# Two MoE routers: the logits matmuls turned round, router weights held and tokens streamed on four strips of the array

## The chip, the cores and the metric

One core of a Trainium2 chip runs the whole kernel in one launch. The metric is the device time of that core in microseconds (us), as the median of several runs. The kernel uses TensorE (matmuls and transposes, which write to PSUM), VectorE, ScalarE, GpSimd, and SyncE, which issues most of the DMAs.

## The reference

The model is a tower of two layers over 2 x 1024 tokens of width 192. Layer 0 is an embedding, attention with 12 heads and a mixture of 8 experts, one for each token. Layer 1 is a small state-space block, and then a block with attention, a dense MLP and a mixture of 4 experts, two for each token. What matters here is how tokens find their experts:

```python
# layer 0
logits = xt @ Ws + bs                     # (2048, 192) @ (192, 8)
probs = jax.nn.softmax(logits, axis=-1)
routes = jnp.argmax(probs, axis=-1)
prob_max = jnp.max(probs, axis=-1)
...
# layer 1
xm = _ln(x, ln2_g, ln2_b)
logits = xm @ gate_w.T + gate_b           # (2048, 192) @ (192, 4)
topv, topi = jax.lax.top_k(logits, TOPK)  # TOPK = 2
gates = jax.nn.softmax(topv, axis=-1)
```

## The kernel before, in words

The 2048 tokens are 16 blocks (NB) of 128, in 4 groups (NG) of 512 (G). The residual stream H lies in SBUF with tokens on the partitions. The program is a list of phases; within a phase each engine has its own instruction stream, and semaphores order them against each other. The phases around the change are, in each layer, a normalisation (`ln`), the router (`router`) and the experts (`experts`).

The normalisation: VectorE scales each block (line 372), TensorE transposes it (line 395) so that the features lie on the partitions, and ScalarE copies each of the 8 half groups (4 groups x 2 chunks of features) out of PSUM into XN (line 383, in the second layer line 385 with gain and bias). Each copy raises the semaphore ln_done. The second chunk of features covers features 64 to 191, and the weights of its first 64 rows are zero, as those features are in the first chunk.

The router: for each block TensorE holds the 128 tokens as the stationary operand and streams the router's 8 or 4 columns of weights (line 785), two chunks summed in PSUM, so that the logits come out with tokens on the partitions: 16 blocks side by side in one bank. VectorE waits for the semaphore logits (line 819), adds the bias (line 821), and picks the largest logits (line 812). TensorE then counts with two matmuls (lines 788, 789), and VectorE works out in a long serial chain, each instruction waiting for the one before, in which slot each token goes (lines 837 to 875). A one-hot matmul (line 793) turns slots back into tokens. The semaphore tokens_ready (line 875) lets GpSimd gather the tokens of the first expert tiles by indirect DMA (line 956) from XROWS, a copy of the normalised tokens in memory that SyncE stored in the router's phase (line 896). SyncE fetches the weights of the first experts as soon as it knows them (line 871). The experts then run tile by tile, 256 tokens a tile: transposes (line 989), up (lines 999, 1001), Gelu (line 1049), down (line 1011), bias (line 1070).

In the attention TensorE multiplies the probabilities by the values in a layout of four strips (line 557): the stationary operand has 32 columns (VW), and four matmuls write to partitions 0 to 31, 32 to 63, 64 to 95 and 96 to 127 of one PSUM bank:

```python
for j in range(4):
    last = pe.matmul(PS[VW * j:VW * (j + 1), 7, 0:S // 4], VS[:, s, kb, :], PR[:, x % 8, j * (S // 4):(j + 1) * (S // 4)],
                     start=kb == 0, stop=kb == 7)
```

Of the kernel before, what the change touches and what calls it, by code (L numbers as in the profile page):

```python
# [5 lines left out]
F32 = mybir.dt.float32  # L6
# [3 lines left out]
ALU = mybir.AluOpType  # L10
# [3 lines left out]
P = 128  # L14
B, S, D = 2, 1024, 192
T = B * S
DC, DH = 2, 96
D2 = D - P
G = 512
NG = T // G  # L20
NB = T // P
# [3 lines left out]
VW = 32  # L25
# [4 lines left out]
E0, E1 = 8, 4  # L30
# [9 lines left out]
for _n in ("bv0", "bv1"):  # L40
# [8 lines left out]


RECURRING = [
    "counted", "slot_onehot", "slots_placed", "tokens_ready", "rows_stored", "y_loaded0", "y_loaded1", "y_loaded2", "y_loaded3", "combined",
    "tile_experts", "xt_evac", "tile_turned", "y_evac", "bo_added", "cxT_ready", "cx_turned", "k_taken", "max_whole", "exp_router", "kq_0", "kq_1", "kq_2", "kq_3", "ln_done", "ln_dve", "ln_root", "ln_scaled", "ln_turned",
    "ln_var", "logits", "max_part", "max_parts", "max_split", "max_turned", "mlp_added",
    "mlp_b2_added", "mlp_down", "mlp_gelu", "mlp_up", "mlp_w0", "mlp_w1", "mlp_v0", "mlp_v1", "mrow_0", "mrow_1", "mrow_2",
# [19 lines left out]
def build(nc, A, out):  # L75
    ctx = ExitStack()
    with ctx:
        def sb(name, shape, dt):
            return ctx.enter_context(nc.sbuf_tensor(name, shape, dt))
# [3 lines left out]
        def sem(name):  # L83
            if name not in sems:
                sems[name] = ctx.enter_context(nc.semaphore(name))
            return sems[name]
# [17 lines left out]
        PS = ctx.enter_context(nc.psum_tensor("PS", [P, 8, 512], F32))  # L104
        H = sb("H", [P, NB, D], F32)
        XN = sb("XN", [P, DC, T], F32)
        c96 = sb("c96", [DH, N96], F32)
        c128 = sb("c128", [P, N128], F32)
        rows = sb("rows", [P, NROW], F32)
        ident = sb("ident", [P, P], F32)  # L110
# [2 lines left out]
        wqkv = [sb(f"wqkv{l}", [P, DC, 2 * D], F32) for l in range(2)]  # L113
        wv = [sb(f"wv{l}", [P, DC, D], F32) for l in range(2)]
        wo = [sb(f"wo{l}", [DH, DC, D], F32) for l in range(2)]
        wr = [sb(f"wr{l}", [P, DC, E], F32) for l, E in enumerate((E0, E1))]
        upper = sb("upper", [P, P], F32)
        ones = sb("ones", [P, P], F32)
        smask = sb("smask", [P, 2, P], F32)
# [15 lines left out]
        def at(shape, dt, reset=None):  # L135

            if reset is not None:
                cur[0] = reset
            n = 1
            for s in shape[1:]:  # L140
                n *= s
            words = n if dt in (F32, I32) else (n + 1) // 2
            o = cur[0]
            cur[0] += words
            assert cur[0] <= ARENA, (cur[0], ARENA)
            v = arena[0:shape[0], o:o + words]
            if dt != F32:
                v = v.bitcast(dt)
            if len(shape) > 2:
                names = "abcdef"[:len(shape) - 1]  # L150
                v = v.rearrange(f"p ({' '.join(names)}) -> p {' '.join(names)}", **{k: s for k, s in zip(names, shape[1:])})
            return v
# [34 lines left out]
        W2s = at([P, 2, FC, D], F32)  # L187
        B1s = at([P, 2, FC], F32)
        HT = at([P, 2, FC, G], F32)
        LG = at([P, NB, E0], F32)  # L190
        L2 = at([P, NB, E0], F32)
        EX = at([P, NB, E0], F32)
# [586 lines left out]

        def router_pe(pe, l, n):  # L780
            E = (E0, E1)[l]
            for b in range(NB):
                pe.wait_ge(sem("ln_done"), DC * (b // 4 + 1))
                for k in range(DC):
                    last = pe.matmul(PS[:, 0, b * E:(b + 1) * E], XN[:, k, b * P:(b + 1) * P], wr[l][:, k, :], start=k == 0, stop=k == 1)  # L785
            last.then_inc(sem("logits"), 1)
            pe.wait_ge(sem("shifted"), 1)
            pe.matmul(PS[:, 1, 0:P], upper[:, :], SELF[:, :], start=True, stop=True)
            pe.matmul(PS[:, 2, 0:P], ones[:, :], SELF[:, :], start=True, stop=True).then_inc(sem("counted"), 1)
            KB, w = TOPK[l] * NB, 4 * NT[l]  # L790
            for n in range(KB):
                pe.wait_ge(sem("slot_onehot"), n + 1)
                last = pe.matmul(PS[:, 7, 0:w], OLO[:, n, :], RHS[:, w * n:w * (n + 1)], start=n == 0, stop=n == KB - 1)
            last.then_inc(sem("slots_placed"), 1)
# [8 lines left out]
        def router_dve(v, l):  # L803
            E, K = (E0, E1)[l], TOPK[l]
            KB = K * NB
            c = Chain(v, sem("router_dve"))
            lg, l2, ex = (x[:, :, 0:E] for x in (LG, L2, EX))
            sel = SELF[:, :].rearrange("p (k b e) -> p k b e", k=K, e=E)
# [3 lines left out]
            def largest(m, out_sel):  # L812
                c(v.tensor_reduce(m, lg, AX, ALU.max))
                c(v.tensor_tensor(out_sel, lg, wide(m), ALU.is_equal))
                c(v.tensor_tensor(out_sel, out_sel, rank, ALU.mult))
                c(v.tensor_reduce(t3[:, :], out_sel, AX, ALU.max))
                c(v.tensor_tensor(out_sel, rank, wide(t3[:, :]), ALU.is_equal))

            v.wait_ge(sem("logits"), 1)
            o = ROW["bs"] if l == 0 else ROW["gb"]  # L820
            c(v.tensor_tensor(lg, PS[:, 0, 0:NB * E].rearrange("p (b e) -> p b e", e=E),
                              rows[:, o:o + E].unsqueeze(1).broadcast_to([P, NB, E]), ALU.add))
            largest(t1[:, :], sel[:, 0])
            if l == 0:
                c(v.tensor_tensor(l2, lg, wide(t1[:, :]), ALU.subtract))
# [24 lines left out]
            nt, w = NT[l], 2 * NT[l]  # L850
# [130 lines left out]
        def moe_pe(pe, l):  # L981
# [21 lines left out]
            def down(i, x):  # L1003
# [5 lines left out]
                for r in range(2):  # L1009
                    for f in range(FC):  # L1010
                        last = pe.matmul(PS[:, 7, r * D:(r + 1) * D], HT[:, s, f, r * P:(r + 1) * P], W2s[:, s, f, :], start=f == 0, stop=f == FC - 1)  # L1011
                    last.then_inc(sem("mlp_down"), 1)
# [15 lines left out]
        def moe_act(act, l, gain=None, bias=None):  # L1028
# [14 lines left out]
            def gelu(i, x):  # L1043
# [3 lines left out]
                for f in range(FC):  # L1047
                    act.wait_ge(sem("mlp_up"), 12 * i + 6 * x + f + 1)
                    act.activation(HT[:, s, f, 0:R], PS[:, 1 + f, 0:R], ACT.Gelu, bias=B1s[:, s, f:f + 1])\  # L1049
                       .then_inc(sem("mlp_gelu"), 1)  # L1050
# [55 lines left out]
        def mlp_pe(pe):  # L1106
# [12 lines left out]
            def down(g):  # L1119
                pe.wait_ge(sem("x_evac"), NG * DC)  # L1120
                pe.wait_ge(sem("mlp_gelu"), FC * (g + 1))
                for q in range(4):
# [3 lines left out]
                    for f in range(FC):  # L1126
                        last = pe.matmul(PS[:, 4 + q, 0:D], HT[:, g % 2, f, q * P:(q + 1) * P], W2s[:, 0, f, :],  # L1127
                                         start=f == 0, stop=f == FC - 1)
# [9 lines left out]
        def mlp_act(act):  # L1138
            for g in range(NG):
                if g >= 2:  # L1140
                    act.wait_ge(sem("mlp_down"), 4 * (g - 1))
                for f in range(FC):
                    n = FC * g + f
                    act.wait_ge(sem("mlp_up"), n + 1)
                    act.activation(HT[:, g % 2, f, :], PS[:, n % 4, :], ACT.Gelu, bias=B1s[:, 0, f:f + 1]).then_inc(sem("mlp_gelu"), 1)

# [217 lines left out]
        def router(l, n):  # L1364
            return dict(pe=lambda e: router_pe(e, l, n), act=lambda e: router_act(e, l), dve=lambda e: router_dve(e, l),
                        sp=lambda e: router_sp(e, l))
# [154 lines left out]
```

## Time and profile before

| | us |
|---|---|
| median of 3 runs | 1381.85 (1380.23 to 1382.64) |
| the profiled execution | 1384.11 |
| its span, first to last instruction | 1382.3 |
| TensorE busy in it | 1160.3 (84%) |
| VectorE busy | 758.6 (55%) |
| ScalarE busy | 648.0 (47%) |
| GpSimd busy | 268.5 (19%) |

The mean granted clock of TensorE was 0.921 of full speed. In the views of the trace PE is TensorE, PEld its weight loads (which overlap its matmuls), DVE is VectorE, ACT is ScalarE, POOL is GpSimd and SP is SyncE; SPq are DMAs that SyncE issued. An f32 matmul of the source leaves two records, a transpose leaves one. "L785" is line 785 of the kernel. A shape such as 128*32 128x256 reads: 128 rows by 32 columns of the array, 256 streamed columns.

### The profile page before, as it was taken

To read this page: it belongs to the slowest core of one execution; us is meant where nothing else is said; L and a number is where in the kernel's file an instruction comes from. 1 tells how busy PE (TensorE), PEld (TensorE's weight loads), DVE (VectorE), ACT (ScalarE), POOL (GpSimd) and SP (SyncE) were. 2 spreads that over 40 slices of the span, in tenths; PEclk is the share of its full clock that TensorE was granted. 3 is DMA by queue.
4 is the path that set the end of the run, shared out by engine and by line. 5 is a ranking of instruction groups with operands and counts; after the bars stand their busy time and mean duration, and the time that the engine had idled before them with its cause. 6 is when DMAs were issued, how large, how long until landed. Compare 5 with 4: busy or idle time off the path is not lost. (4 is left out here: it accounts for less than half of the span.)

```text
span 1382.3 us, 23105 instructions
## 1 busy us (share of the span) xinstructions
PE 1160.3 (84%) x7632; PEld 674.2 (49%) x7632; DVE 758.6 (55%) x1683; ACT 648.0 (47%) x951; POOL 268.5 (19%) x460
## 2 busy tenths in 40 slices
PE   3789999999983999667458999999999986599993
PEld 2353333333382888631225333333336665488882
DVE  2689999999543000137468999999961135100003
ACT  3546666666730333136045666666674221233330
POOL 4331110011002344210022301111001000344431
PEclk9999999999975999978579999999999995699997
DMA  7122222222012566400113222222201011466665
GB/s 103 13 35 36 37 35 35 30 29 35 2 46 97 154 188 194 131 10 18 51 46 47 36 33 30 33 35 35 35 2 35 0 46 46 123 196 192 193 187 169
DMA packets 63253, 96.63 MB, mean 70 GB/s; under 512 B 21132, under 2 KB 41236, under 8 KB 62932
## 3 DMA queue, kind: packets, MB, share of 16 engines
q1 hardware_dynamic: 55972, 81.32, 25.9%
q0 software_dynamic: 7040, 13.90, 3.7%
q8 instruction: 35, 0.57, 0.2%
q10 hardware_dynamic: 176, 0.59, 0.2%
q14 instruction: 30, 0.25, 0.1%
HBM read 63.36 MB, written 13.24 MB: 55 GB/s over the span
## 5 line engine op out<-in xcount | busy, mean ns | idle before, releaser
L683 DVE TENSOR_REDUCE arena<-PS 128x1 f32<-128x512 f32 x768 | 488.3, 684 | 41.6 <-PE PS L535 41.3
L622 ACT ACTIVATE arena<-PS 128x1024 f32<-128x1024 f32 x384 | 372.0, 1021 | 144.2 <-PE PS L545 143.7
L535 PE MATMUL PS<-arena 96*128 96x512 bf16 x768 | 269.8, 384 | 29.1 <-DVE arena L683 20.9
L545 PE MATMUL PS<-arena 99*128 99x512 bf16 x768 | 228.2, 380 | 4.5 <-DMA arena<-arena 1.8
L557 PE MATMUL PS<-arena 128*32 128x256 f32 x3072 | 205.6, 385 | 0.3 <-ACT arena L622 0.3
L1070 DVE TENSOR_TENSOR arena<-PS,arena 128x384 f32<-128x384 f32 x34 | 19.0, 558 | 305.8 <-PE PS L1011 305.8
L535 PEld LDWEIGHTS PS<-arena 96*128 96x128 bf16 x768 | 74.0, 97 | 191.3 <-DVE arena L683 101.1
L1011 PE MATMUL PS<-arena 128*128 128x192 f32 x816 | 141.6, 331 | 1.6 <-DVE arena L1070 1.6
L1011 PEld LDWEIGHTS PS<-arena 128*128 128x128 f32 x816 | 131.7, 190 | 12.8 <-issue 12.8
L557 PEld LDWEIGHTS PS<-arena 128*32 128x32 f32 x3072 | 80.1, 109 | 106.1 <-issue 55.3
L1049 ACT ACTIVATE arena<-PS,arena 128x256 f32<-128x256 f32 x204 | 78.0, 481 | 86.4 <-PE PS L1001 86.4
L545 PEld LDWEIGHTS PS<-arena 99*128 99x128 bf16 x768 | 69.3, 98 | 87.5 <-issue 15.0
L956 POOL DMA_INDIRECT arena<-xrows,arena x68 | 69.0, 1015 | 209.9 <-DVE arena L875 179.4
L645 POOL TENSOR_TENSOR arena<-arena,ones 128x8 bf16<-128x8 f32 x48 | 9.7, 202 | 481.1 <-DVE arena L688 481.1
L963 POOL DMA_INDIRECT yrows<-arena x68 | 67.2, 988 | 165.9 <-DVE arena L1070 155.6
L999 PE MATMUL PS<-arena 128*128 128x256 f32 x408 | 97.0, 389 | 0.0
L999 PEld LDWEIGHTS PS<-arena 128*128 128x128 f32 x408 | 77.5, 197 | 9.7
L395 PE MATMUL PS<-ident,arena 128*128 128x128 f32 x160 | 30.8, 377 | 58.0 <-DVE arena L372 58.0
L1039 ACT ACTIVATE arena<-PS,c 128x256 f32<-128x256 f32 x38 | 19.4, 562 | 84.4 <-PE PS L989 84.4
L395 PEld LDWEIGHTS PS<-ident,arena 128*128 128x128 f32 x160 | 28.3, 197 | 61.3 <-issue 32.8
L1001 PE MATMUL PS<-arena 64*128 64x256 f32 x408 | 53.2, 394 | 0.0
L989 PE MATMUL PS<-ident,arena 128*128 128x128 f32 x136 | 22.8, 294 | 27.8 <-DMA arena<-xrows,arena 26.3
(169 smaller groups left out, 1086.2 us busy)
## 6 DMA issues: line engine op xcount, KB each, us to landing
arena<-in_moe_w SPq DMA_DIRECT2D x68, 576.0 KB, 4.2
arena<-arena SPq DMA_DIRECT2D x96, 96.0 KB, 2.7
arena<-arena SPq DMA_DIRECT2D x96, 64.0 KB, 2.7
arena<-yrows SPq DMA_DIRECT2D x12, 384.0 KB, 5.4
arena<-in_moe_b SPq DMA_DIRECT2D x34, 96.0 KB
arena<-arena SPq DMA_DIRECT2D x96, 32.0 KB, 2.3
arena<-arena SPq DMA_DIRECT2D x192, 1.5 KB
xrows<-arena SPq DMA_DIRECT2D x2, 1536.0 KB, 6.6
```

What stands on the lines that cost most here:

```text
L395: last = pe.transpose(PS[:, j, q * P:(q + 1) * P], XT[:, b, both(k)], ident[:, :])
L535: pe.matmul(PS[:, bank, :], KQ[1][s][0:KA, qb * P:(qb + 1) * P], KQ[0][s][0:KA, half * 512:(half + 1) * 512], start=True, stop=True).then_ ...
L545: last = pe.matmul(PS[:, 2 + 2 * (x % 2) + half, :], KQ[0][s][:, kb * P:(kb + 1) * P], KQ[1][s][:, half * 512:(half + 1) * 512], start=Tru ...
L557: last = pe.matmul(PS[VW * j:VW * (j + 1), 7, 0:S // 4], VS[:, s, kb, :], PR[:, x % 8, j * (S // 4):(j + 1) * (S // 4)], start=kb == 0, st ...
L622: act.activation(PR[:, x % 8, :].rearrange("p (a b) -> p a b", a=2), PS[:, 2 + 2 * (x % 2):4 + 2 * (x % 2), :], ACT.Exp, scale=HD ** -0.5) ...
L683: v.tensor_reduce(MH[:, s, qb, half:half + 1], PS[:, sq_slot(x, half)[0], :], AX, ALU.max).then_inc(sem("max_part"), 1)
L956: pool.indirect_dma_start(XIN[:, j % 2, r, :], None, XROWS[l], bass.IndirectOffsetOnAxis(ap=TOK[:, c:c + 1], axis=0))\
L963: pool.indirect_dma_start(YROWS[l], bass.IndirectOffsetOnAxis(ap=DEST[:, c:c + 1], axis=0), YB[:, j % 2, r, :], None)\
L999: pe.matmul(PS[:, 1 + f, 0:R], W1s[:, s, f * P:(f + 1) * P], XTT[:, s, f % 2, :], start=True, stop=False)
L1001: pe.matmul(PS[:, 1 + f, 0:R], w1_rest(s, f), rest(XTT[:, s, 1 - f % 2, :], f % 2), start=False, stop=True).then_inc(sem("mlp_up"), 1)
L1011: last = pe.matmul(PS[:, 7, r * D:(r + 1) * D], HT[:, s, f, r * P:(r + 1) * P], W2s[:, s, f, :], start=f == 0, stop=f == FC - 1)
L1049: act.activation(HT[:, s, f, 0:R], PS[:, 1 + f, 0:R], ACT.Gelu, bias=B1s[:, s, f:f + 1])\
```

## The change

The router's weights become the stationary operand, padded with zeros from 8 or 4 columns to 32, and the tokens are streamed, 512 at a time. The four groups of tokens go to the four strips of the array and come out on 32 partitions each of one PSUM bank. VectorE copies the bank to SBUF in two halves (LT), TensorE transposes it in four pieces into another bank, and VectorE adds the bias from there, reading with a stride. TensorE now waits for all eight evictions of the normalisation before its first logits matmul. Two semaphores are new.

```diff
-        wr = [sb(f"wr{l}", [P, DC, E], F32) for l, E in enumerate((E0, E1))]
+        wr = [sb(f"wr{l}", [P, DC, VW], F32) for l in range(2)]
...
+        LT = at([P, G], F32)
...
         def router_pe(pe, l, n):
             E = (E0, E1)[l]
-            for b in range(NB):
-                pe.wait_ge(sem("ln_done"), DC * (b // 4 + 1))
-                for k in range(DC):
-                    last = pe.matmul(PS[:, 0, b * E:(b + 1) * E], XN[:, k, b * P:(b + 1) * P], wr[l][:, k, :], start=k == 0, stop=k == 1)
+            pe.wait_ge(sem("ln_done"), NG * DC)
+            for k in range(DC):
+                for g in range(NG):
+                    last = pe.matmul(PS[VW * g:VW * (g + 1), 0, :], wr[l][:, k, :], XN[:, k, g * G:(g + 1) * G], start=k == 0, stop=k == 1)
             last.then_inc(sem("logits"), 1)
+            for q in range(4):
+                if q % 2 == 0:
+                    pe.wait_ge(sem("logits_evac"), q // 2 + 1)
+                last = pe.transpose(PS[:, 3, q * P:(q + 1) * P], LT[:, q * P:(q + 1) * P], ident[:, :])
+            last.then_inc(sem("logits_turned"), 1)
             pe.wait_ge(sem("shifted"), 1)
...
             v.wait_ge(sem("logits"), 1)
+            for q in range(2):
+                v.tensor_copy(LT[:, 2 * q * P:2 * (q + 1) * P], PS[:, 0, 2 * q * P:2 * (q + 1) * P]).then_inc(sem("logits_evac"), 1)
+            v.wait_ge(sem("logits_turned"), 1)
             o = ROW["bs"] if l == 0 else ROW["gb"]
-            c(v.tensor_tensor(lg, PS[:, 0, 0:NB * E].rearrange("p (b e) -> p b e", e=E),
-                              rows[:, o:o + E].unsqueeze(1).broadcast_to([P, NB, E]), ALU.add))
+            c(v.tensor_tensor(lg.rearrange("p (g q) e -> p g q e", q=4),
+                              PS[:, 3, :].rearrange("p (q g e) -> p g q e", q=4, e=VW)[:, :, :, 0:E],
+                              rows[:, o:o + E].unsqueeze(1).unsqueeze(1).broadcast_to([P, NG, 4, E]), ALU.add))
...
-    arrays["wr0"] = padded(w["L0_ffn_Ws"])
-    arrays["wr1"] = padded(w["L1_ffn_gate_w"].T)
+    for l, a in enumerate((w["L0_ffn_Ws"], w["L1_ffn_gate_w"].T)):
+        arrays[f"wr{l}"] = padded(np.concatenate([a, np.zeros((D, VW - a.shape[1]), np.float32)], 1))
```

## Rows read from the trace of the kernel before

**Rows 1.** The page, busy time of TensorE: us, share of the span, instructions.

```profile
PE 1160.3 (84%) x7632; PEld 674.2 (49%) x7632; DVE 758.6 (55%) x1683; ACT 648.0 (47%) x951; POOL 268.5 (19%) x460
```

**Rows 2.** The chain that ended last, in order of time: start, length, piece.

```profile
1142.67 11.99 PE PS L785 x64
```

**Rows 3.** Timeline of the first router: start us, us, engine, line, operation.

```profile
398.28 6.57 PE L395 MATMUL PS<-ident,arena 128*128 128x128 f32 x32 [5.11 <-DVE arena L372]
...
402.50 0.42 SPq L896 DMA_DIRECT2D xrows<-arena  x1
...
403.83 1.70 ACT L383 ACTIVATE XN<-PS 128x512 f32<-128x512 f32 x3 [0.26 <-PE PS L395]
...
404.95 11.58 PE L785 MATMUL PS<-wr,XN 128*128 128x8 f32 x64
...
416.57 0.29 DVE L821 TENSOR_TENSOR arena<-PS,rows 128x128 f32<-128x128 f32 x1 [14.09 <-PE PS L785]
...
418.91 0.80 PE L788 MATMUL PS<-arena,upper 128*128 128x128 f32 x2 [2.38 <-DVEq L830]
...
431.90 0.18 DVE L875 TENSOR_SCALAR arena<-arena 128x30 int32<-128x30 int32 x1
...
432.87 1.02 POOL L956 DMA_INDIRECT arena<-xrows,arena  x1 [68.70 <-DVE arena L875]
```

**Rows 4.** Timeline of the second router.

```profile
1137.71 6.20 ACT L385 ACTIVATE XN<-PS,c 128x512 f32<-128x512 f32 x8 [2.14 <-PE PS L395]
...
1142.67 11.98 PE L785 MATMUL PS<-wr,XN 128*128 128x4 f32 x64
...
1154.69 0.23 DVE L821 TENSOR_TENSOR arena<-PS,rows 128x64 f32<-128x64 f32 x1 [14.07 <-PE PS L785]
```

**Rows 5.** Line 785 alone, weight loads from 408 us on: min/median/max ns.

```profile
L785 PEld LDWEIGHTS PS<-wr,XN x40: 333/333/334, 407.8 to 416.1; 128*128 128x128 f32 x40
```

**Rows 6.** Stretches: length, busy of PE, PEld, DVE, ACT, POOL, granted clock, DMA.

```profile
404.00:405.00 1.00, 0.89 (x9) 0.66 (x7) 0.00 (x0) 0.98 (x3) 0.00 (x0) 0.99 1.03 326
...
408.00:409.00 1.00, 1.00 (x6) 1.00 (x6) 0.00 (x0) 0.00 (x0) 0.00 (x0) 0.50 0.37 115
...
1144.00:1145.00 1.00, 1.00 (x10) 1.00 (x9) 0.00 (x0) 1.00 (x1) 0.00 (x0) 0.86 1.04 327
1145.00:1146.00 1.00, 1.00 (x7) 1.00 (x6) 0.00 (x0) 0.26 (x1) 0.00 (x0) 0.50 1.04 325
```

**Rows 7.** Timeline of TensorE in the attention, line 557 on four strips.

```profile
205.78 1.07 PE L557 MATMUL PS<-arena 128*32 128x256 f32 x16
...
206.24 0.61 PE L557 MATMUL PS<-arena 128*32 128x256 f32 x8
206.79 0.39 PE L535 MATMUL PS<-arena 96*128 96x512 bf16 x1
```

**Rows 8.** Line 1113, 512 f32 columns: at half clock, full clock, and the chain.

```profile
L1113 PE MATMUL PS<-XN,arena x3: 1030/1062/1062, 1062.8 to 1064.5; 128*128 128x512 f32 x3
...
L1113 PE MATMUL PS<-XN,arena x4: 592/592/697, 1066.9 to 1068.3; 128*128 128x512 f32 x4
...
1069.91 1.91 PE PS L1113 x4
```

**Rows 9.** Lines 306 and 1070, VectorE reading PSUM: min/median/max ns.

```profile
L306 DVE COPY H<-PS x16: 345/358/358, 19.6 to 36.9; 128x192 f32<-128x192 f32 x16
...
L1070 DVE TENSOR_TENSOR arena<-PS,arena x34: 557/558/559, 459.9 to 1359.0; 128x384 f32<-128x384 f32 x34
```

**Rows 10.** Line 395, transposes, 403 to 405 us and 399 to 403 us.

```profile
L395 PE MATMUL PS<-ident,arena x8: 272/273/421, 403.6 to 404.6; 128*128 128x128 f32 x8
...
L395 PE MATMUL PS<-ident,arena x16: 421/421/422, 399.8 to 402.9; 128*128 128x128 f32 x16
```

**Rows 11.** Timeline of TensorE, line 999 in the first two expert tiles.

```profile
445.22 4.33 PE L999 MATMUL PS<-arena 128*128 128x256 f32 x12
...
451.47 2.76 PE L999 MATMUL PS<-arena 128*128 128x256 f32 x12
```

More of the change, by code:

```diff
@@ L51 @@
 RECURRING = [
-    "counted", "slot_onehot", "slots_placed", "tokens_ready", "rows_stored", "y_loaded0", "y_loaded1", "y_loaded2", "y_loaded3", "combined",
+    "counted", "logits_evac", "logits_turned", "slot_onehot", "slots_placed", "tokens_ready", "rows_stored", "y_loaded0", "y_loaded1", "y_loaded2", "y_loaded3", "combined",
     "tile_experts", "xt_evac", "tile_turned", "y_evac", "bo_added", "cxT_ready", "cx_turned", "k_taken", "max_whole", "exp_router", "kq_0", "kq_1", "kq_2", "kq_3", "ln_done", "ln_dve", "ln_root", "ln_scaled", "ln_turned",
```

## The prediction, made before the changed kernel was run

> **What bounds the kernel.** TensorE is busy for 84% of the span [rows 1], so I first asked which of its stretches lie on the chain that ended last. That chain, in order of time, holds the second router's logits (line 785) as one piece of 11.99 us, in which nothing else stands [rows 2]. The timelines of both routers show the same picture. First router: the last normalised group is evicted by ScalarE at 405.53 (403.83 + 1.70), TensorE runs 64 short records of line 785 from 404.95 for 11.58 us, and VectorE, idle until then, starts line 821 at 416.57 [rows 3]. From there a serial VectorE chain runs to line 875 (431.90), which releases GpSimd's gather at 432.87, and TensorE has nothing to do for the experts before that. Second router: eviction ends at 1143.91 (1137.71 + 6.20), logits 11.98 us, line 821 at 1154.69 [rows 4]. So in both places the end of the logits, whatever clock or engine sets it, moves everything behind it one for one.
>
> What sets those 11.6 us is the weight load. Each record streams 8 or 4 columns, but loads 128 columns of tokens, at 333 ns a load in the slow part [rows 5]. The granted clock matters too: 0.99 at 404 to 405 us, 0.50 (the 1.2 GHz level) from 408 on in the first router; 0.86 and then 0.50 from 1145 in the second [rows 6].
>
> **What goes.** Both logits stretches: 32 matmuls each (64 records, as an f32 matmul leaves two). Counted is only the time from TensorE's start to line 821.
>
> **What comes, 1: the start.** Before, the first block waited only for its own group; now TensorE waits for all eight evictions. Starts: 405.53 + 0.03 = 405.56 and 1143.91 + 0.03 = 1143.94, where the old ones were 404.95 and 1142.67 [rows 3, 4]. That delay of 0.6 and 1.3 us is in the sums below.
>
> **2: the matmuls.** 2 chunks x 4 groups = 8 matmuls, 16 records, each streaming 512 f32 columns over 32 weight columns. Line 557 has this very layout in the attention: stationary of 32 columns, four outputs on four strips of one bank, f32, but 256 columns. Its 16 records take 1.07 us together at 0.38 to 0.40 each, so four strips go in one slot of (1.07 - 0.40)/3 = 0.22 us and 16 records are four such slots [rows 7]. In a line, 16 slots would take 3.5 us. For 512 f32 columns line 1113 gives the slot: four records in 1.91 us, last one 0.59, so (1.91 - 0.59)/3 = 0.44 at full clock; at half clock starts are (1064.5 - 1062.8)/2 = 0.85 apart and one lasts 1.06 [rows 8]. Twice the columns take twice the slot, so the stream sets it and I carry the factor of four over. New stretch, four slots: 1.91 us at full clock, 3 x 0.85 + 1.06 = 3.61, with 0.04 for the strips' stagger 3.65, at half.
>
> Which clock? It was full at 404 to 407 after nearly six microseconds of transposes [rows 3, 6], and the first router's matmuls (405.56 to 407.47) fit into that. I take 1.91. In the second router the clock fell at about 1144.7 (0.86 of the slice 1144 to 1145 [rows 6]); by then 0.78 us of the new stretch is done, some 1.0 us of streaming is left, and at half clock that is 1144.7 + 2.0 + 0.2 = 1146.9, a stretch of 2.9 us. Whether the denser stream keeps the clock up is open; both ends are kept.
>
> **3: the copies.** Two VectorE copies of 128x256 f32 out of PSUM. 128x192 takes 358 ns and 128x384 takes 558 [rows 9], about 1.04 ns an element, so 0.43 each. Back to back: 0.86. The first releases transposes 0 and 1, the second transposes 2 and 3.
>
> **4: the transposes.** Only the last pair is exposed: 0.03 + one spacing + one record. At half clock 16 transposes start from 399.8 to 402.9, 0.21 apart, and last 421 ns [rows 10]: 0.66. At full clock one lasts 272 ns [rows 10], and with half the spacing it is 0.03 + 0.11 + 0.27 = 0.41. The first pair is hidden under the second copy. Copies and turn: 1.27 to 1.52 after the matmuls. I take 1.4 for the first router and 1.5 for the second.
>
> Leaving the strips has a price of its own: line 557's last eight records begin at 206.24 and take 0.61, so the last four begin at 206.24 + 0.61 - 0.38 = 206.47, and the next full-width matmul follows at 206.79, 0.32 later instead of 0.22 [rows 7]. That is 0.1 us. It falls here under the wait for the first copy, and entering falls under the wait for the last eviction, so the sum has nothing for it. The Trainium skill, TensorEngine Tiling (Array Packing), section Key Properties, says that a change of tiling mode drains TensorE, which speaks against this change; by that rule with neither switch hidden the gain would be 0.4 us smaller (four switches at the trace's 0.1).
>
> **5: edits at nothing.** Line 821 reads its logits with a stride; the element count is the same (128 or 64), and I take the same duration. The weights grow from 8 and 4 columns to 32, two small loads at the very start, with other loads behind first use; the copy buffer only shifts addresses. SyncE and GpSimd queues lose and gain no instruction. The XROWS store issued at 402.50 leaves the DMA engines in the slice 408 to 409, whose share is 0.37 [rows 6], 23 us before the gather needs it, so it is not next in line. What is next in line is VectorE's own chain.
>
> **Sum.** First router: line 821 at 405.56 + 1.91 + 1.4 = 408.87 instead of 416.57: 7.7 us. Second: 1143.94 + 2.9 + 1.5 = 1148.3 instead of 1154.69: 6.4 us. Together 14.1. Bounds: both at full clock, 7.8 + 7.6 = 15.4; both at half, 405.56 + 3.65 + 1.52 = 410.73 and 1149.11, so 5.8 + 5.6 = 11.4. On top, the counting matmuls (line 788, 0.80 us at half clock [rows 3], and line 789 like it) might meet a clock still up: up to 0.5 us a router more. Against that, the experts' first matmuls run at half clock anyway (12 records of line 999 in 4.33 us, later 2.76 [rows 11]); if the clock's rise falls one such dozen later or earlier, a router moves by up to 1.6 us either way. The profiled execution took 1384.1 for a span of 1382.3, and the median of the runs shown is 1381.85, 2.3 below; the difference of 14.1 is taken off the median: 1367.8.
>
> **Rivals.**
> (a) Strips in a line, full clock: 16 slots of 0.43 are 6.9 + 0.2 us. Line 821 at 405.56 + 7.1 + 1.4 = 414.0 and 1152.4: gain 2.5 + 2.3, 1377. Against it: rows 7. For it: only that 512 columns on four strips are nowhere in this trace. 3%.
> (b) Slower: strips in a line and the clock at half, 16 x 0.854 + 0.2 = 13.9 us, longer than the weight loads that went. Line 821 at 421.0 and 1159.3, 4.4 + 4.7 later: 1391. It decides from a stretch of about 9.5 us on. 3%.
> (c) The gain is taken back: the gather waits for something with its own time, the XROWS store or the expert weights. The store ends 23 us early and the weights are fetched only after VectorE's chain, so they move with it. 1382. 2%.
> (d) The change does as it says, with the clock at half in both: 1370.4. The clock fell while TensorE was busy with line 785 [rows 6], so it can. It is inside the forecast's case (92% in all) and sets its upper end.
>
> **How the numbers follow.** The forecast's case spans 1381.85 - 15.4 to - 11.4, 1366.4 to 1370.4, widened by the clock of the experts' start and the counting matmuls to 1364 to 1372. With its 92% and a little for what lies past its ends, that holds 8 in 10 or better; (a) and (b) lie outside. The runs shown spread by 2.4 us, so about 0.2% is what a measurement tells from no change. Faster 0.95 (forecast and (a)), same 0.02, slower 0.03.
>
> **What would show it.** Line 785's successor: 16 records of 128x512 with 32 columns in about 2 us, 3.7 at half clock, and not 7 or 14. Two copies of 0.43 us, four transposes, line 821 about 3.3 us (first) and 4.4 us (second) after the last eviction. From line 821 to the gather unchanged, 16.3 us in the first router. The expert stretch unchanged within 1.6 us. Wrong would be records of the strips starting one after the other by 0.4 us or more, or a new idle piece of GpSimd or TensorE between line 875 and the first expert matmul.

## The result, and the profile after

| | before | after |
|---|---|---|
| median, us | 1382.24 (1380.23 to 1386.73, 4 runs) | 1369.34 (1363.97 to 1370.55, 4 runs) |
| span of the profiled execution, us | 1382.3 | 1367.4 |
| TensorE busy in it, us | 1160.3 | 1140.8 |

The ratio of after to before is 0.9888, 95% interval 0.9865 to 0.991: 12 to 19 us faster. The prediction said 1367.8 and 1364 to 1372. A second measurement of the same kernel (e1) gave 0.9879, interval 0.986 to 0.9897.

The timeline of the first router after the change, to be read against [rows 3]; line numbers have moved by one to ten (786 is the logits, 827 the copies, 791 the transposes, 830 the bias add, 885 and 966 the old 875 and 956):

```profile
398.25 6.59 PE L396 MATMUL PS<-ident,arena 128*128 128x128 f32 x32 [5.11 <-DVE arena L373]
...
403.81 1.71 ACT L384 ACTIVATE XN<-PS 128x512 f32<-128x512 f32 x3 [0.26 <-PE PS L396]
...
405.58 1.92 PE L786 MATMUL PS<-XN,wr 128*32 128x512 f32 x16 [0.74 <-ACT XN L384]
...
407.57 0.76 DVE L827 COPY arena<-PS 128x256 f32<-128x256 f32 x2 [5.11 <-PE PS L786]
...
408.05 0.77 PE L791 MATMUL PS<-ident,arena 128*128 128x128 f32 x4 [0.55 <-DVE arena L827]
408.85 0.29 DVE L830 TENSOR_TENSOR arena<-PS,rows 128x128 f32<-128x128 f32 x1 [0.53 <-PE PS L791]
...
425.15 1.02 POOL L966 DMA_INDIRECT arena<-xrows,arena  x1 [61.02 <-DVE arena L885]
```

TensorE now sits idle for 0.74 us until the last eviction, then its 16 records take 1.92 us. VectorE waits on them, copies, waits 0.53 us for the last transpose and adds the bias at 408.85, where it was 416.57. From the add to the gather it is 425.15 - 408.85 = 16.30 us, as before (432.87 - 416.57). The second router, against [rows 4]:

```profile
1127.26 6.24 ACT L386 ACTIVATE XN<-PS,c 128x512 f32<-128x512 f32 x8 [2.14 <-PE PS L396]
...
1133.56 1.92 PE L786 MATMUL PS<-XN,wr 128*32 128x512 f32 x16 [1.33 <-ACT XN L386]
...
1136.83 0.22 DVE L830 TENSOR_TENSOR arena<-PS,rows 128x64 f32<-128x64 f32 x1 [0.53 <-PE PS L791]
...
1140.20 0.49 PE L794 MATMUL PS<-arena,upper 128*128 128x128 f32 x2 [3.41 <-DVEq L840]
...
1159.07 4.06 POOL L966 DMA_INDIRECT arena<-xrows,arena  x1 [102.39 <-DVE arena L885]
```

The last eviction ends at 1133.50 and the add starts 3.33 us later; before it was 1154.69 - 1143.91 = 10.78. Line 794, the counting matmul, takes 0.49 us where line 788 took 0.80 in the first router before [rows 3]: the clock is still up. The chain in order of time has the logits as this piece, where [rows 2] has 11.99:

```profile
1133.56 1.97 PE PS L786 x16
```

And the granted clock stayed full through both new stretches and the transposes behind the first, where before it fell within the logits (columns as in rows 6; the granted clock is third from the end):

```profile
408.00:409.00 1.00, 0.77 (x4) 0.40 (x4) 0.47 (x2) 0.00 (x0) 0.00 (x0) 1.00 0.34 109
...
1132.00:1133.00 1.00, 0.22 (x3) 0.00 (x0) 0.00 (x0) 1.00 (x3) 0.00 (x0) 1.00 1.00 327
1133.00:1134.00 1.00, 0.45 (x4) 0.16 (x8) 0.00 (x0) 0.93 (x2) 0.00 (x0) 1.00 1.01 325
1134.00:1135.00 1.00, 1.00 (x16) 0.26 (x8) 0.00 (x0) 0.85 (x1) 0.00 (x0) 1.00 1.02 327
1135.00:1136.00 1.00, 0.48 (x8) 0.00 (x0) 0.45 (x2) 0.00 (x0) 0.00 (x0) 1.00 0.99 320
```

### The profile page after: what moved, and what is told of

Read it like the earlier page. It is cut to its first block and busy times, and to the rows that moved or that the text cites. A ratio compares the mean times of both kernels' runs of the same rounds, so it can differ in the third digit from the quotient of the medians.

```text
span 1367.4 us, 22933 instructions
## 1 busy us (share of the span) xinstructions
PE 1140.8 (83%) x7544; PEld 649.6 (48%) x7544; DVE 759.5 (56%) x1687; ACT 647.8 (47%) x951; POOL 268.5 (20%) x460
```

## The experiments

The theory: the whole gain is the time from the last eviction to the bias add in the two routers, and it rests on two things, weights held instead of tokens, and four strips at once. The runs add a third, the clock, which e2 takes up. One table holds what all profiles say. Each entry is a difference of starts in a timeline, in us: "add" is from the end of the last eviction to the start of the bias add; "router" is from the first transpose of the normalisation to the first gather; "state space" is from the first statistics instruction of its normalisation to that of the next one.

| profile | add 1 | add 2 | router 1 | router 2 | state space | gather 2 to end | span |
|---|---|---|---|---|---|---|---|
| before | 11.04 | 10.78 | 34.59 | 41.02 | 95.77 | 204.84 | 1382.3 |
| e5, before again | 11.22 | 10.78 | 34.58 | 41.04 | 95.55 | 205.04 | 1384.0 |
| e8, layout only | 11.32 | 7.66 | 34.56 | 37.90 | 95.02 | 204.85 | 1381.1 |
| after | 3.33 | 3.33 | 26.90 | 33.10 | 94.33 | 208.32 | 1367.4 |
| e1, after again | 3.33 | 3.33 | 26.75 | 33.39 | 93.98 | 204.84 | 1367.3 |
| e2, full array | 8.51 | 8.51 | 31.48 | 38.76 | 93.98 | 205.83 | 1374.6 |
| e3, first router only | 3.33 | 7.88 | 26.56 | 37.87 | 94.22 | 203.15 | 1365.5 |
| e4, earlier start | 2.84 | 2.66 | 26.24 | 32.21 | 94.55 | 205.41 | 1361.4 |
| e6, second router only | 11.07 | 3.33 | 34.58 | 33.07 | 93.71 | 204.34 | 1372.1 |
| e7, loops swapped | 3.38 | 3.38 | 26.77 | 33.12 | 93.36 | 204.46 | 1365.4 |

The expectations of e5 and e8 give the state-space part of the kernels with the change in either router as 93.7 to 94.3 and 93.1 to 94.3. Counted from the first statistics instruction, as here, these profiles have 93.36 to 94.55.

**e1: the changed kernel again.** No edit.

> The changed kernel once more, for a narrower interval and a second profile. Theory A (the gain lies in the two routers alone, 7.7 and 7.5 us from the last eviction to the bias add): again 1.92 us for the logits records and 3.3 us from the last eviction to the bias add in both routers, ratio 0.988 to 0.990 against before. Rival B (a good part of the gain was the clock's luck elsewhere): the routers repeat, but the median moves by 3 us or more. The expert stretch of layer 1 was 2.3 us longer after the change than before; if that belongs to the change it is there again, if it is the clock's it is elsewhere or gone.

Median 1366.41 (before 1382.36), ratio 0.9879, interval 0.986 to 0.9897. Both routers repeat to the hundredth in "add". The last part, 208.3 us in the first profile after, is 204.84, as before the change; so those 3.5 us were not the change's. Theory A stands. The median moved by 2.9 us from 1369.34, just under the 3 us that rival B asked for; with 4 runs each, that is within the spread of the first four (6.6 us).

**e2: no strips.** The tile of weights is 7 x 32 columns wide with the router's columns in the middle, so that a slice of 128 has them at 32g:

```diff
-                    last = pe.matmul(PS[VW * g:VW * (g + 1), 0, :], wr[l][:, k, :], XN[:, k, g * G:(g + 1) * G], start=k == 0, stop=k == 1)
+                    last = pe.matmul(PS[:, 0, :], wr[l][:, k, VW * (3 - g):VW * (7 - g)], XN[:, k, g * G:(g + 1) * G], start=k == 0 and g == 0, stop=k == 1 and g == 3)
```

> Weights held and tokens streamed as in the change, but each matmul uses all 128 columns of the array, the router's weights standing at columns 32g of a tile of zeros and all four groups summed into one bank, so that the logits land where the strips put them and all that follows is the same. Theory A (four strips share one slot of 0.43 us): 16 records in a line, 16 x 0.43 + 0.16 = 7.0 us instead of 1.92 at full clock, bias add 5.1 us later in each router, 10 us over the changed kernel, about 1379, and still 2 to 3 us under the kernel before. Rival C (turning the operands round is what pays and the strips give little): within 3 us of the changed kernel. On the clock: if it fell in the kernel before because its records streamed only 8 or 4 columns, it stays full through the 7 us here; if it falls some time after the transposes whatever streams, it falls to half in here too and the stretch is 9 to 11 us, the whole kernel 1383 or more.

Ratio 0.9951 (0.9932 to 0.9971), median 1375.54, which is 9.1 over e1 on the same chip. The timeline of its first router, and the granted clock in it:

```profile
406.12 7.13 PE L786 MATMUL PS<-XN,wr 128*128 128x512 f32 x16 [0.74 <-ACT XN L384]
```

```profile
406.00:409.00 3.00, 2.88 (x7) 1.44 (x8) 0.00 (x0) 1.35 (x2) 0.00 (x0) 1.00 1.01 322
409.00:413.00 4.00, 4.00 (x10) 1.52 (x8) 0.00 (x0) 0.00 (x0) 0.00 (x0) 1.00 0.00 1
418.00:419.00 1.00, 0.00 (x0) 0.00 (x0) 0.89 (x4) 0.00 (x0) 0.00 (x0) 0.57 0.00 0
```

The stretch is 7.13 us instead of 1.92, and "add" 8.51 - 3.33 = 5.18 us longer in both routers. So theory A held and rival C fell: of some 16 us in the medians, the form without strips brings about 7 (4 to 9 by its interval) and the strips about 9. In the two "add" columns it is 4.8 and 10.4. The absolute 1379 was some 3 us too high, since it was counted from 1369. The clock stayed at full through all 7.13 us, beyond the place where it fell under the old records of 8 columns.

That matters for what the 7 us are. At full clock the old code's weight loads take 192 ns (the median) and not 333:

```profile
L785 PEld LDWEIGHTS PS<-wr,XN x25: 186/192/338, 1142.7 to 1145.9; 128*128 128x128 f32 x25
```

In all five profiles with old code its records start 0.112 us apart at full clock and 0.213 apart at half, with 8 columns streamed or with 4. So an estimate for all 64 at full clock is 63 x 0.112 + 0.25 = 7.3 us, where e2 takes 7.13, and the old code starts 0.6 to 1.3 us earlier and has nothing to turn back. By this estimate its "add" would be 6.8 and 6.1 us, less than e2's 8.51. So what e2 gains over the kernel before is the clock, which didn't fall under its records; with the clock at full in both, holding the weights without the strips would lose. The strips' part, 8.51 against 3.33, is measured at full clock on both sides. Of the 15.2 us that the change took off the two "add" columns, some 6 would be left if the old code kept the full clock. No run holds the old code at full clock to its end, so the split stays an estimate.

**e3: the first router alone.** Router 0 as after, router 1 as before, by an `if l == 0` on both engines.

> The change in the first router alone, the second as before (with the padded weight tile). Theory A (additive): gain 7.7 us of 15, ratio 0.9945, the second router's records take 11.6 to 12.0 us and its clock falls within them as before. Rival B: a gain of 4 or less, or of 11 or more.

Ratio 0.9918 (0.99 to 0.9935): 11.3 us, not 7.7, and by its own bound that speaks for rival B. The old code in the second router took less time than in the first profile:

```profile
1130.07 9.48 PE L798 MATMUL PS<-wr,XN 128*128 128x4 f32 x64
```

```profile
1130.00:1134.00 4.00, 3.93 (x36) 3.94 (x36) 0.00 (x0) 2.99 (x4) 0.00 (x0) 1.00 1.00 326
1134.00:1135.00 1.00, 1.00 (x11) 1.00 (x10) 0.00 (x0) 0.00 (x0) 0.00 (x0) 0.92 0.53 169
1135.00:1139.00 4.00, 4.00 (x21) 4.00 (x20) 0.00 (x0) 0.00 (x0) 0.00 (x0) 0.50 0.02 4
```

The old code, 9.48 us instead of 11.98 [rows 4], with the weight tile padded to 32 columns as the only difference of this matmul in the source: here the clock fell 4.8 us into the stretch, in the first profile 2.1 us into it (1142.67 to 1144.7 [rows 4, 6]). So the old stretch has no fixed price over these kernels, and the gain of replacing it has none either. It accounts for 3 us of this run's surplus (router 2: 37.87 instead of 41.02). The state-space part gives 1.5 more, which led to e5, e6 and e8.

**e4: start earlier.** The wait is cut in two.

```diff
-            pe.wait_ge(sem("ln_done"), NG * DC)
+            pe.wait_ge(sem("ln_done"), NG * DC - 1)
             for k in range(DC):
                 for g in range(NG):
+                    if k == 1 and g == NG - 1:
+                        pe.wait_ge(sem("ln_done"), NG * DC)
```

> The changed kernel with its first wait cut in two: matmuls start when seven of the eight evictions are done, and only the last one (second chunk, fourth group) waits for the eighth. Theory A: the start moves forward by 0.5 us in the first router and 0.65 in the second and so does the bias add: 2.8 us from the last eviction to the add, 1.1 us off the whole, too little for the ratio to tell. Rival D: the strips can't start apart from each other, and the add stays at 3.3 us after the last eviction.

"add" came to 2.84 and 2.66 where 2.8 was expected; rival D fell. Ratio 0.9864 (0.9843 to 0.9884), median 1362.95. That is the lowest median of all, but its interval overlaps e1's, as was expected of 1.2 us.

**e5: the kernel before again.** No edit.

> The kernel before once more, for a second profile of it. In its first profile the old logits stretches took 11.6 and 12.0 us; in the second router of e3, where that code stood unchanged, they took 9.5, as the clock fell later in them. Theory E (the old stretch depends on where in it the clock falls, so that the gain differs from run to run): stretches between 9.5 and 12 here too, and the state-space part (from its normalisation to the next) between 94 and 96 us. Rival F (the change itself made the state-space part 1.7 us shorter, as it was 93.7 to 94.3 in all five profiles that have it in the first router): 95.5 to 96 here again.

Ratio to the other runs of itself 0.9995 (0.9978 to 1.0013). The stretches were 11.81 and 11.95 us, the state-space part 95.55. Both profiles of this very kernel thus have long stretches in both routers; the short ones, 9.48 in e3 and 9.03 in e8, stand only in kernels with the padded tile. Neither theory is hurt: E allows the values, and F asked for them.

**e6: the second router alone.** As e3 with `if l == 1`.

> The change in the second router alone. Theory A (additive): from the last eviction to the bias add 3.3 us in the second router, 11 (or 9, where the clock falls late) in the first; gain 5 to 7.5 us, ratio 0.9945 to 0.9965; with e3's 0.992 the two make up the 0.988 of the whole change. Rival F (something other than the routers' own time makes up 2 us or more): if it hangs on the change in the first router, the state-space part takes 95.5 us or more here as before.

Ratio 0.9947 (0.9927 to 0.9968), "add 2" 3.33, "add 1" 11.07. The shares of e3 and e6 add up to 0.0082 + 0.0053 = 0.0135 against e1's 0.0121, the same within intervals of 0.002 each: the two routers are additive. The state-space part took 93.71 us although the first router was the old one, so what shortened it isn't the change in the first router.

**e7: loops swapped.** `for g` outside, `for k` inside.

> The changed kernel with its two loops swapped: the group outside, the chunk inside, so that two matmuls of one strip stand next to each other in the program. Theory G (TensorE takes matmuls in the order of the program, and one waits for its own strip, with those behind it): only neighbours on different strips overlap, and the records take from 10 to 13 slots of 0.43 us, 4.5 to 5.6 us instead of 1.92; the bias add is 3 us later in each router, 5 to 6 us over the changed kernel. Rival H (strips have queues of their own, or their loads are drawn ahead far enough): 1.9 to 2.4 us, and no difference.

Theory G fell. The ratio is 0.9914 (0.9883 to 0.9946), median 1370.10, 3.7 over e1's with overlapping intervals, so the ratios can't tell the two orders apart and the profiles have to. The records of its first router (min/median/max ns, first and last start):

```profile
L786 PE MATMUL PS<-XN,wr x16: 592/592/617, 407.5 to 408.8; 128*32 128x512 f32 x16
```

The first starts at 407.5 and the last at 408.8, so all 16 stand in four slots of 0.43 us again; the stretch is 1.95 us instead of 1.92, and "add" 3.38 instead of 3.33, in both routers. The Trainium skill, TensorE: Matmul & The Clock Gate, section Part 3: Packing small matmuls — row/col tiling, says that matmuls keep the order of the program in start and end; by that rule, with two matmuls of a strip next to each other, the stretch would have been some 5 us, an estimate from slots of 0.43 us. The measurement decides: whatever the order in which they start, neighbours on one strip didn't hold up the other strips. The trace doesn't name a record's strip, so how that comes about stays open.

**e8: the layout alone.** The kernel before with the padded weight tiles (the logits matmul reads columns 0 to E of them), the unused buffer LT and the two unused semaphores.

> The kernel before with only what the change adds around its work: the weight tiles padded to 32 columns (8 or 4 of them used), the copy buffer laid out but unused, the two semaphores counted but unused. Both routers compute as before. Rival F, as it now stands (the state-space part took 95.8 and 95.5 us in the two profiles of the kernel before and 93.1 to 94.3 in the seven of kernels that share this layout): 93 to 94.5 us here too, and a ratio of about 0.9985. Theory E (the clock's rises and falls meet that part by chance): anything between 93 and 96, and a ratio of 1.000; a value over 95 would speak against F, one under 94.5 leaves both open.

Ratio 0.999 (0.9972 to 1.0007), state-space part 95.02 us. That is at the 95 over which a value was to speak against theory F, outside F's 93 to 94.5, and yet 0.5 to 0.8 us under the two profiles of the kernel before; and the ratio can't tell 0.9985 from 1. What makes the state-space part 1.0 to 2.4 us shorter in the other seven stays open. Its second router is one more instance of the old code with a late fall of the clock, 9.03 us:

```profile
1144.43 9.03 PE L786 MATMUL PS<-wr,XN 128*128 128x4 f32 x64
```

The two late falls, e3 and e8, are both in the second router of kernels with the padded tile. The padding doesn't change the pace of the records at either clock, and with it the first router's stretches are as long as without (11.61 and 11.92 us). Whether it moves the place of the clock's fall in the second router isn't shown.

## Why the prediction was right, and where a step missed

**What bounds.** Right. All that was taken between last eviction and bias add came off the routers one for one: 7.7 us in "add 1", 7.7 in "router 1" (34.59 - 26.90). What sets the old stretch was told in part: that 8 and 4 streamed columns have the same pace fits weight loads setting it, but the forecast gave them as 333 ns "in the slow part" and put no size on the clock. By the estimate at e2 4.3 to 4.7 us of each long stretch are the clock.

**The start.** 405.56 was forecast, 405.58 measured, 0.06 us after the last eviction and not 0.03.

**The matmuls, first router.** 1.91 forecast from rows 7 and 8, 1.92 measured. e2 isolates the factor of four: 7.13 against 1.92.

**The matmuls, second router.** This step missed. It put the fall of the clock where the old records had it (at 1144.7, a stretch of 2.9 us), but the clock is no property of the place. The stretch was 1.92 us in every profile of the strips (1.95 in e7), in both routers, and the clock was full throughout. "add 2" was 3.33 us where 4.4 was forecast, and 1.0 of that is the stretch, 1.92 for 2.9; so the second router's gain was sized 1.1 us too low, inside the bounds given.

**Copies and turn.** Forecast 0.86 for the two copies and 1.27 to 1.52 in all; measured 0.76 and, from the end of the records to the add, 408.85 - 407.50 = 1.35. The second copy starts before the first one's row ends, which "0.43 each, back to back" didn't have. The turn at full clock, from the end of the copies to the add, took 0.53 where 0.41 was forecast, as the transposes start 0.16 us apart and not 0.11; so two small misses cancel.

**Edits at nothing.** The strided add took 0.29 and 0.22 us, as the plain one did. No wait for the stored rows came up: from the add to the first gather it is 16.30 us in both. Leaving the strips was hidden under the first copy, as forecast: the first transpose starts at 408.05, 0.05 us after the first copy ends (407.57 + 0.43). e2, which has no strips, has the same 0.05 us there (413.78 against 413.73). No run here has a switch exposed on the path.

**Counting matmuls.** "Up to 0.5 us a router" was right for one of them: in the second router of the first profile after, line 794 took 0.49 us; the way from add to gather there is 22.24 us against 22.75. In e1 it is 22.75 again.

**The sum.** The forecast of 14.1 was taken from one profile in which both old stretches were slow. The routers gave 7.7 + 7.9 = 15.6 in the profile after, against that profile of before. Against an execution like e8's or e3's the second one gives 37.90 - 33.10 = 4.8. That the number came so near is in part luck. The routers gave 1.5 us more than forecast and the state-space part, for which it had nothing, 1.4, while the part from the second gather to the end was 3.5 longer in that profile, outside the 1.6 allowed for the expert stretch, and in e1 it was 204.84 again as before the change. The medians, 12.9 and 16.0 us under theirs, stand on either side of 14.1. The forecast had noise in the new stretch and in what follows, but took the old stretch as fixed, and this is the wider one: 9.0 to 12.0 us for the same work, though both profiles of the kernel before itself had 12.0. The measured ratio, 12 to 19 us, holds 14.1.

**Rivals.** (a) and (b), the strips in a line: none; the stretch never took over 1.95 us. e2 shows what (a) would have given: (a)'s 2.5 and 2.3 us are just what its two "add" columns gave, and its median gave 7. (b)'s half clock didn't come in e2's 7.13 us. (c): none, the gathers moved with VectorE's chain.

## What to carry to other kernels

When a few output columns meet many rows, look at which operand pays, and at which clock: here 64 loads of 128 columns cost 11.6 us, of which 4.3 are the clock's fall by the estimate at e2. The same product with the small operand held costs 7.1 with the clock up, no gain by itself by that estimate, and 1.9 on four strips, plus 1.35 to turn the result back. It is the strips that pay for the turn. A term that another line of the same kernel already shows in the same layout can be forecast to some hundredths of a us. And before taking a stretch's time as the gain of removing it, ask whether the clock fell inside it, and work out the time at either clock as the bounds: a second profile of the kernel before (e5) gave 11.95 us again and wouldn't have shown the 9.0 to 9.5 of e3 and e8.

## What the runs showed of the hardware

- Swapping the two loops, so that matmuls of one strip are neighbours, cost 0.03 us (1.95 against 1.92), where waiting in line would have cost about 3 by the estimate at e7.
- The 64 old records of the second router took 9.03, 9.48, 11.95 and 11.98 us (the first two with a padded weight tile), by where in them the granted clock fell from full to half: 5.3, 4.8, 2.1 and 2.1 us into the stretch.
- Records that hold 128 columns and stream 8 or 4 started 0.112 us apart at full clock and 0.213 at half, the same for 8 as for 4.
- The granted clock stayed at full through 7.13 us of records of 512 columns (e2) in a place where it fell under the old records.
